# Expert tiles and closing stage of an attention and expert layer written as one block

## What was changed

Blocks three and four become one. The norm statistics of the attention outputs (square, sums, epsilon term, reciprocal) are taken a quarter at a time behind the expert tiles. The square roots of all chunks then follow in four operations. x is loaded to eight buffers of its own during the expert tiles. The expert results are loaded to eight buffers, which lie in the room of the expert weights and biases, once all scatters have landed. Attention outputs are normalised and turned up to two chunks ahead. The weights come straight from `weight` and no copies `yw`, `d1x` are made. All loops of both stages are written out; the experts of eight tiles (and the two after) are packed into two words of three bits each, loaded once for eight tiles and unpacked with a shift and a mask of registers.

The core of the diff (the old closing stage, all of it removed, is above):

```diff
...
+                    of_tile = rcmp[:, SLOT_TILES * E:].rearrange("p (i n) -> p i n", n=BLOCK)
+                    NR = SLOT_TILES // BLOCK
+                    nc.vector.tensor_scalar(in_block[:, :, 0:BLOCK], of_tile, float(E - 1), None, ALU.min)
+                    nc.vector.tensor_scalar(in_block[:, 0:NR - 1, BLOCK:], of_tile[:, 1:, 0:2], float(E - 1), None,
+                                            ALU.min)
+                    then(nc.vector.memset(in_block[:, NR - 1:NR, BLOCK:], 0.0))
+                    words = in_block.rearrange("p i (w n) -> p (i w) n", n=PER_WORD)
+                    then(nc.vector.tensor_tensor(words, words, place_of.unsqueeze(1).broadcast_to(
+                        [P, 2 * NR, PER_WORD]), ALU.mult))
+                    then(nc.vector.tensor_reduce(word_sums, words, AX.X, ALU.add))
+                    nc.vector.tensor_copy(expert_words[:, :, 0:2], word_sums.rearrange("p (i w) -> p i w", w=2))
...
+            room = [gub_room[:, n * words:(n + 1) * words] for n in range(2)]
+            room += [dn_room[:, n * words:(n + 1) * words] for n in range(2)]
+            room += [gu_room[:, n * words:(n + 1) * words] for n in range(4)]
+            yg = [r.rearrange("p (t k d) -> p t k d", t=CT, k=TOP_K) for r in room]
...
+                @block.sync
+                def _(sp):
+                    x_v = x.rearrange("(c t p) d -> c p t d", c=NCH, p=P)
+                    out_v = out.rearrange("(c t p) d -> c p t d", c=NCH, p=P)
+                    y_v = y_dram[0:TOP_K * T, :].rearrange("(k c t p) d -> k c p t d", k=TOP_K, c=NCH, p=P)
+                    for c in range(NCH):
+                        sp.wait_ge(y_ready, seen(4 * c + 1, 0))
+                        sp.dma_start(xr[c][:], x_v[c]).then_inc(xr_loaded, 16)
+                    for u in range(2):
+                        sp.wait_ge(y_stored[u], 16 * (NIT3 + 1))
+                    for c in range(NCH):
+                        for k in range(TOP_K):
+                            sp.dma_start(yg[c][:, :, k, :], y_v[k, c]).then_inc(y_loaded[c], 16)
+                    for c in range(NCH):
+                        sp.wait_ge(res_ready, c + 1)
+                        sp.dma_start(out_v[c], xr[c][:]).then_inc(stored, 16)
+                    sp.wait_ge(stored, 16 * NCH)
...
+                        eng.load(registers, expert_words[0:1, bass.ds(i, 1), 0:2].rearrange("p o n -> p (o n)"))
+                        words = [bass.RuntimeValue.of_register_unchecked(r, min_val=0,
+                                                                         max_val=(1 << EXPERT_BITS * PER_WORD) - 1)
+                                 for r in registers]
+                        return [((words[n // PER_WORD] >> EXPERT_BITS * (n % PER_WORD)) & (E - 1)
+                                 ).with_bounds(min_val=0, max_val=E - 1) for n in range(BLOCK + 2)]
...
-                    with eng.Fori(0, NIT3 - 2) as it:
-                        e = load(it)
-                        step(it, 1, e)
-                        step(it, 2, e)
-                    e = load(NIT3 - 2)
-                    for n in (1, 2, 3, 4):
-                        step(NIT3 - 2, n, e)
+                    last = SLOT_TILES // BLOCK - 1
+                    for j in range(last + 1):
+                        e = load(j)
+                        for n in range(1, BLOCK + 1):
+                            step(j * (BLOCK // 2), n, e)
...
+                    def turn_norms(c):
+                        pe.wait_ge(on_ready, c + 1)
+                        pe.wait_ge(onT_ready, 2 * max(c - 1, 0))
+                        for k in range(2):
+                            for t in range(HT):
+                                for i in range(HC):
+                                    n = t * HC + i
+                                    last = nc.tensor.transpose(tbank[c % 2][k][:, n * P:(n + 1) * P],
+                                                               On[c % 2][:, k * HT + t, i * P:(i + 1) * P], ident[:])
+                            last.then_inc(on_turned, 1)
+                    def project(c):
+                        if c >= 2:
+                            pe.wait_ge(gated, c - 1)
+                        for k in range(2):
+                            pe.wait_ge(onT_ready, 2 * c + k + 1)
+                            for t in range(HT):
+                                for i in range(HC):
+                                    last = nc.tensor.matmul(wbank[c % 2][k][:, t * D:(t + 1) * D],
+                                                            OnT[c % 2][:, k * HT + t, i, :], wo_sb[:, i, :],
+                                                            start=(i == 0), stop=(i == HC - 1))
+                            last.then_inc(att_bank, 1)
+                    pe.wait_ge(y_ready, seen(NIT3 - 1, 1))
+                    turn_norms(0)
+                    turn_norms(1)
+                    for c in range(NCH):
+                        project(c)
+                        if c + 2 < NCH:
+                            turn_norms(c + 2)
...
+                    def squares(m):
+                        i, part = divmod(m, NORM_TILES)
+                        if part or i >= NIT:
+                            return
+                        if i == 0:
+                            act.wait_ge(o_kept, credited(NIT - 1, NP, NP))
+                        else:
+                            act.wait_ge(summed, i)
+                        nc.scalar.activation(sq[:], VO[:, i].rearrange("p t d -> p (t d)"), ACT.Square
+                                             ).then_inc(squared, 1)
                     def step(it, n, e):
                         rows_out(it, n + 2)
                         gate_curve(it, n + 1)
                         act_out(it, n)
+                        squares(2 * it + n)
                     run_steps(act, step)
+                    def turned_out(c):
+                        if c >= 2:
+                            act.wait_ge(att_bank, 2 * (c - 1))
+                        for k in range(2):
+                            act.wait_ge(on_turned, 2 * c + k + 1)
+                            nc.scalar.copy(OnT[c % 2][:, k * HT:(k + 1) * HT].rearrange("p t c n -> p (t c n)"),
+                                           tbank[c % 2][k]).then_inc(onT_ready, 1)
+                    def first_expert(c):
+                        act.wait_ge(y_loaded[c], 16 * TOP_K)
+                        for t in range(CT):
+                            last = nc.scalar.activation(yg[c][:, t, 0, :], yg[c][:, t, 0, :], ACT.Copy,
+                                                        scale=weight[:, c * CT + t, 0:1])
+                        last.then_inc(ff_half, 1)
+                    def out_curve(c):
+                        act.wait_ge(ff_ready, c + 1)
+                        nc.scalar.activation(yg[c][:, :, 1, :], yg[c][:, :, 0, :], ACT.Silu).then_inc(ft_ready, 1)
+                    act.wait_ge(inverted, 2 * NIT)
+                    for b in range(B):
+                        of = norm[:, b * (NH // 2):(b + 1) * (NH // 2), :].rearrange("p i n -> p (i n)")
+                        nc.scalar.activation(of, of, ACT.Sqrt, scale=gain ** 2).then_inc(norm_ready, 1)
+                    nc.scalar.activation(silu_table[:], ident[:, 0:1], ACT.Silu)
+                    turned_out(0)
+                    turned_out(1)
+                    for c in range(NCH):
+                        first_expert(c)
+                        out_curve(c)
+                        if c + 2 < NCH:
+                            turned_out(c + 2)
...
+                    dve.wait_ge(d1_kept, credited(NIT - 1, 2, 1))
+                    d1p = d1_all[:].rearrange("p (n u) t -> p n t u", u=2)
+                    nc.vector.tensor_tensor(d1e[:], d1p, d1p, ALU.mult).then_inc(d1_squared, 1)
+                    def norms(m):
+                        i, part = divmod(m - 1, NORM_TILES)
+                        if not 0 <= i < NIT:
+                            return
+                        if part == 0:
+                            dve.wait_ge(squared, i + 1)
+                            nc.vector.tensor_reduce(norm[:, i, :], sq[:].rearrange("p (a c) -> p a c", c=GROUP), AX.X,
+                                                    ALU.add).then_inc(summed, 1)
+                        if part == 1:
+                            dve.wait_ge(d1_squared, 1)
+                            dve.wait_ge(summed, i + 1)
+                            per_head = norm[:, i, :].rearrange("p (n a) -> p n a", a=DH // GROUP)
+                            nc.vector.scalar_tensor_tensor(
+                                out=per_head, in0=d1e[:, i].rearrange("p t u -> p (t u)").unsqueeze(2)
+                                .broadcast_to([P, QT * 2, DH // GROUP]), scalar=GROUP * RMS_EPS, in1=per_head,
+                                op0=ALU.mult, op1=ALU.add).then_inc(guarded, 1)
+                        if part >= 2:
```

(116 more changed lines are left out.)

210 lines of the change are left out of this document (removed).

## What the kernel has to compute

```python
# x: (4, 1024, 256); 8 heads of 2 x 32; 8 experts of 256, the best two for each token
xn = layernorm(x)                                     # over the 256 features
attn = softmax(first half) - lambda * softmax(second half)   # causal, per head
o = attn @ v                                          # (4, 8 heads, 1024, 32)
o = o.reshape(b, nh, s, nh, 32 // nh)                 # groups of 4 values
o = o * rsqrt(mean(o * o, axis=-1) + 1e-6) * (1 - L_INIT)
s = o.transpose_and_join_heads() @ wo.T
gate, up = split(xn @ gate_up[e] + bias[e])           # the token's two experts e
act = (clip(up, -7, 7) + 1) * g * sigmoid(1.702 * g)  # g = min(gate, 7)
g = silu(sum over the two of w[e] * (act @ down[e] + bias[e]))
out = x + s * g
```

## Baseline

| what | value |
|---|---|
| time, median of 3 runs | 1067.05 us (1066.12 to 1068.31) |
| profiled execution: its time, its span | 1073.48 us, 1071.8 us |
| busy share of the span: PE, DVE, ACT, POOL | 86%, 84%, 72%, 27% |
| expert tiles, 760 to 960 us: distance of two uses of the same line | about 3.04 us |
| closing stage, 985 to 1072 us: reciprocals `root` L1746, DVE | 14.0 us in 8 |
| sums of squares `square_sum` L1727, DVE | 8.5 us in 7 |
| function table loads at L1676 and L1681, ACT | 10.3 us in 8 and 10.3 us in 8 |
| Silu `ft` L1681, ACT | 8.4 us in 8 |
| gating `ft` L1768 and sum `xr` L1772, DVE | 10.3 us in 16 and 9.8 us in 8 |
| projection L1640, PE | 38.4 us in 128 |

### Profiler output for the unedited kernel

The page is one execution under the profiler, slowest core; times in us unless marked ns, Lnnn a source line. Parts: engine busy times, 40 slices in busy tenths (PEclk is TensorE's granted clock), DMA queues, the critical chain, the costliest instruction groups (busy, mean ns, idle before and its releaser), DMA issues. The chain is left out here.

```text
span 1071.8 us, 24970 instructions
## 1 busy us (share of the span) xinstructions
PE 923.8 (86%) x6626; PEld 649.8 (61%) x6627; DVE 904.7 (84%) x1777; ACT 773.2 (72%) x1983; POOL 285.8 (27%) x478
## 2 busy tenths in 40 slices
PE   4999967898989898989898989897999999993765
PEld 3877755666666666666666666664566566562543
DVE  6777867999999999999999999994666666665887
ACT  3544446999999999999999999996333333333874
POOL 3000001333333323332000010012566666662000
PEclk9999996999999999999999999998999999997788
DMA  6988975757675767576865656431222222225364
GB/s 214 338 292 284 305 292 113 151 130 176 156 160 124 169 161 166 120 162 124 114 128 107 131 103 135 100 79 30 69 83 88 83 83 88 78 83 173 127 219 137
DMA packets 89629, 157.52 MB, mean 147 GB/s; under 512 B 19612, under 2 KB 48796, under 8 KB 89564
## 3 DMA queue, kind: packets, MB, share of 16 engines
q1 hardware_dynamic: 80544, 137.52, 50.6%
q0 software_dynamic: 9056, 19.67, 5.9%
HBM read 104.66 MB, written 52.49 MB: 147 GB/s over the span
## 5 line engine op out<-in xcount | busy, mean ns | idle before, releaser
L1147 DVE TENSOR_REDUCE nmax<-bank 128x1 f32<-128x1024 f32 (+3 forms) x256 | 260.3, 1017 | 6.6 <-PE bank L979 6.6
L1080 ACT ACTIVATE Pr_long<-bank,nmax 128x1024 f32<-128x1024 f32 (+3 forms) x256 | 252.5, 986 | 9.9 <-DVE nmax L1147 9.8
L1107 ACT COPY AT<-bank 128x512 f32<-128x512 f32 (+3 forms) x384 | 177.5, 494 | 3.6 <-PE bank L1018 1.8
L977 PE MATMUL bank<-Ks_first,Qs_first 128*128 128x512 f32 (+3 forms) x384 | 123.7, 412 | 29.3 <-ACT Pr_short L1094 20.3
L1094 ACT ACTIVATE Pr_short<-bank,nmax 128x128 f32<-128x128 f32 (+3 forms) x256 | 138.7, 542 | 9.2 <-DVE nmax L1165 1.7
L1018 PE MATMUL bank<-ident,Pr_long 128*128 128x128 f32 x832 | 127.6, 280 | 18.4 <-DVE Pr_long L1197 18.2
L850 POOL COPY VO<-Ob 128x64 f32 (+1 forms) x128 | 30.4, 238 | 414.5 <-ACT Ob L1116 414.1
L1350 PE MATMUL bank<-gu_sb,xsT 128*128 x288 | 139.7, 609 | 1.2 <-DVE hid L1453 0.5
L1197 DVE SCALAR_TENSOR_TENSOR Pr_long<-Pr_long,coef 128x1024 f32<-128x1024 f32 (+3 forms) x128 | 137.6, 1075 | 0.0
L977 PE MATMUL bank<-Ks_second,Qs_second 128*128 128x512 f32 (+3 forms) x384 | 119.6, 400 | 20.1 <-ACT Pr_short L1094 17.8
L979 PE MATMUL bank<-maskb,identb 128*128 128x128 bf16 x512 | 117.7, 233 | 0.0
(11 more groups left out here) (161 smaller groups left out, 1676.4 us busy)
## 6 DMA issues: line engine op xcount, KB each, us to landing
q_parts<-PARTS SPq DMA_DIRECT2D x32, 512.0 KB, 3.5
k_parts<-PARTS SPq DMA_DIRECT2D x32, 512.0 KB, 4.4
Qs_first<-q_parts SPq DMA_DIRECT2D x64, 256.0 KB
Ks_first<-k_parts SPq DMA_DIRECT2D x64, 256.0 KB
Qs_second<-q_parts SPq DMA_DIRECT2D x64, 256.0 KB
Ks_second<-k_parts SPq DMA_DIRECT2D x64, 256.0 KB
yg<-y_dram SPq DMA_DIRECT2D x16, 512.0 KB, 5.2
X<-x SPq DMA_DIRECT2D x8, 512.0 KB, 6.0
```

What stands on the lines that cost most here:

```text
L977: nc.tensor.matmul(at[:, c0:c1], Qs[head][:, m, q * P:(q + 1) * P], Ks[head][:, m, c0:c1], start=True, stop=(c1 < N))
L1080: nc.scalar.activation(long_probs(p)[:, m, 0:N], long_slot[m][:, 0:N], ACT.Exp, bias=nmax[:, 4 * p + m:4 * p + m + 1], scale=1.0, accum_ou ...
L1107: nc.scalar.copy(AT[u % 6][:, 0:w], tb[u % BANKS][:, 0:w]).then_inc(unit_out, 1)
L1147: nc.vector.tensor_reduce(nmax[:, 4 * p + m:4 * p + m + 1], long_slot[m][:, 0:N], AX.X, ALU.max, negate=True).then_inc(long_maxed, 1)
```

## A guess before measuring

TensorE was to pace the expert tiles, a 6.9 us chain each closing chunk. From 985.6 us, seven chunks, the last chunk and its store gave 1041 us of span, 31 less than 1071.8: 1037 us predicted, range 1029 to 1048.

## Timing with the edit

Run time went down by 2.9%.

| kernel | median us | against the kernel before |
|---|---|---|
| before | 1066.84 (1066.12 to 1068.31, 4 runs) | |
| after | 1035.78 (1034.87 to 1037.87, 4 runs) | 0.9711, 95% interval 0.9699 to 0.9723 |

The kernel is 31.1 us faster, against 30 us forecast, and its 1035.78 us lie 1.2 us from the forecast 1037 us. The profiled execution took 1037.87 us, with a span of 1036.1 us.

The account below looks back on a forecast made before the run.

Parts of the forecast that it names:

- the expert tiles keep their pace: Expert tiles: moved-in statistics fit idle time, VectorE reaching some 2.5 of 3.04 us; stage stays within 2 us.
- the gain lies behind the last result: Closing stage after the last result at 975.1 us: what takes 88 us from 983.5 loses work and waits; span 31 us less.
- The start: Closing stage: first load starts at 978.3 us as before, lands near 983.5; chunks are counted from 985.6 us.
- the chunk is set by a chain: Closing stage: adding, normalising, turning, copying and weighting form a chain over two engines, about 6.9 us a chunk with hops.
- TensorE nearly binds, with 6.3 us a chunk: Closing stage: TensorE needs 6.3 us a chunk, 1.5 to turn and 4.8 to project, nearly binding too.
- What the closing stage loses: Closing stage: two table loads per chunk, sums of squares, 1.75 us reciprocal, loads waiting for a buffer or store go.
- The sum: Closing stage from 985.6 us: six chunks of 6.9, one of 5.3, last chunk 1.7 + 1.1 + 2.7, store 3.5: 1041 us span.

## Looking back

### Why the forecast time was right, and which step was not

**Main cause.** The 31.1 us were gained because the norm statistics of the attention outputs left the closing stage, where VectorE had no room: over six chunks of 9.9 us it was busy for 54.9 of 59.3 us, and 3.76 us a chunk were sums of squares, the epsilon term and the reciprocal. With the statistics put back into the closing stage of the new kernel, ahead of each second chunk, it took 1075.24 us, 39.5 us more, and nothing of the gain was left. Behind the expert tiles the same work takes 31.9 us of VectorE between 760 and 960 us and costs nothing that shows: TensorE stays busy in 200.0 of these 200 us, and the 72 results span 212.4 to 213.4 us with the statistics and 212.5 us without them. The Trainium skill, Perfetto Trace Analysis, section Identifying Performance Opportunities, under Optimization Strategy, says that interleaving stages whose most contended engine differs may help; the trace agrees: TensorE is busy throughout in the tiles, VectorE was in the closing stage.

The 31.1 us are not the 30.1 us of this work, near as the two numbers are. A chunk went from 9.9 to 6.5 us, 3.4 us and not 3.76, as a chain over three engines now sets it. Another 12 us lie ahead of the first sum of a chunk, which starts 14.4 us after the last expert tile and not 26.4: with the statistics ready, two chunks are normalised and one is projected while the first results load. And 11.7 us need the freed transfers too: with the statistics moved but transfers in the old order the kernel took 1047.48 us, 19.7 us less than the kernel before. The function table loads, 20.6 us of ScalarE in eight chunks, went together with the roots; ScalarE was busy for 45.9 of the 59.3 us, less than VectorE, but no run separates the two.

**That the expert tiles keep their pace** was right. Forecast were 0.45 us of VectorE and 0.15 us of ScalarE more a tile and some 2.5 of 3.04 us busy. Measured are 31.9 us in 66 tiles, 0.48 us, and 9.5 us of squares, 0.14 us. VectorE is busy in 160.2 of 200 us, 2.4 us a tile, and tiles are 3.02 us apart in the mean.

**That the gain lies behind the last result** was right. Forecast were 65.9 us from the end of the last `ys` to the end of the span, measured 64.1, and 96.7 before. The start was right too: the second expert's results were to be added from 10.5 us after the last `ys` on, and were from 10.2 us on. That this start alone brings 12 us was not said.

**That the chunk is set by a chain**, 6.9 us long, was right in kind and 0.4 us too long. The forecast called it a chain over two engines, but its parts lie on three, VectorE, TensorE and ScalarE, and so it ran: measured 6.52 us, and once 7.29. The parts summed to 6.5 us, and the hand-overs between engines added to them were already covered, since neighbouring operations of one engine overlap a little. With ScalarE weighting the next chunk's first expert before it copies the turned rows, this chain is cut, and the kernel took 1030.15 us with chunks of 5.38 us.

**That TensorE nearly binds, with 6.3 us a chunk,** was wrong for most chunks. The 6.3 us were taken from stretches of the kernel before in which the granted clock was 0.77 to 0.86 and TensorE waited between its operations. In the new kernel turning took 1.1 us and projecting 3.6 us in most chunks; in two, projecting took 5.1 and 5.3 us. A chunk took 6.52 us with 3.6 and with 5.3 us of projecting, so TensorE did not set it. With the chain cut, TensorE turned and projected a chunk in each 5.38 us, at a granted clock of 1.00 and busy for 13.5 of 16 us, while VectorE was busy for 15.9.

**What the closing stage loses** was a list without prices: table loads, sums, reciprocal, loads that wait for buffers and stores. The list hid that its items are not equal. Freeing the transfers of the kernel before, with its loops over the chunks written out for that, gave 2.7 us. In the new kernel they matter more: with the old order of transfers it took 1047.48 us, 11.7 us more, since a chunk of 6.5 us is shorter than the 9.2 us in which SyncE gets through the store, the wait for it and the next loads. With the statistics back as well it took 1074.64 us, no more than with the statistics alone. The two costs do not add: a pair of chunks with the statistics takes 24.1 us, longer than two rounds of SyncE.

**The sum** ended 4.9 us of span too late (1041 against 1036.1 us): the last tile was done 3.1 us sooner than in the trace of before, the chunks were 1.5 us shorter in all, and the rest is spread. Still the time came out within 1.2 us. The forecast took the difference of two spans, 31 us, off the median time. The profiled execution of before was itself 6.4 us above the median, mostly in its expert tiles (218.0 us against 212.3 us with only the transfers of the closing stage freed), and the difference took that excess out again. The forecast did not name the excess, so it is in part luck that the time came out closer than the span.

Not tried alone: the normalising and projecting ahead of the first results, the roots of all chunks in four operations (and with them the table loads), x loaded behind the tiles without the other transfers changed, and the packing of the experts into words. Writing out the loop over the expert tiles of the kernel before changed nothing that shows (1065.97 us against 1067.2).

### What to carry to other kernels

Where the chain of waits runs through transfers, look at the busiest engine over the same stretch before pricing them: if it works without gaps, the transfers are worth little until its work is shortened (here 2.7 us, where the chain had 27). Work that depends on an earlier stage alone belongs under a stage whose limit is another engine, as long as the engine that takes it keeps some idle time in each period. When an engine's work is cut, the next limit is often an order of operations in one queue that ties engines into a ring; here moving one operation ahead of another gave 5.6 us more.

### What the runs showed of the hardware

- A store of 512 KB landed 2.9 to 3.0 us after its issue in every chunk of the kernel before. In the new kernel with the old order of transfers, four stores issued right behind two loads of 512 KB on the same queue took 7.4 to 7.7 us. The Trainium skill, DMA: Bandwidth & Descriptors, section Queues, rings and completion order, says that each DMA engine takes a ring's descriptors in order; the runs agree with that.
- Issuing is itself held up when loads pile up: in the kernel after the first four loads took SyncE 0.4 to 0.5 us each to issue, the last eight 1.4 us or more, and the sixteen together lasted from 974.8 to 994.2 us, at about 348 GB/s.
- One execution can differ from another by nearly 6 us within one stage: the same loop of expert tiles took 218.0 us in one profiled execution and 212.3 us in another, a mean of 3.07 and of 2.99 us a tile.
